# Shifting the output and layer-norm phases behind four of the seven attentions by one quarter of an item

## What was changed

The first phase step behind an attention of one key tile (cross or window) stood at the first quarter of the item that follows it. It now stands at the second quarter, for `k` = 1, 2, 4 and for samples 0 to 2 of `k` = 6. It stays for the top-16 attention (`k` = 3) and for the last sample of the last attention. Self attentions had an offset of two quarters and keep it. As LN, PROJ and MLP are counted on from the same `q`, all steps of phases 2, 3, 4, 7 and of phase 9 for samples 0 to 2 move by one quarter. No instruction is added or removed.

```diff
 for k, after in enumerate(([1], [2, 3], [4], [5, 6], [7], [8], [9])):
     for s in range(B):
         last_item = ITEMS * k + G * s + G - 1
-        q = 4 * (last_item + 1) + (2 if ATTS[k]["KT"] > 1 else 0)
+        q = 4 * (last_item + 1) + (2 if ATTS[k]["KT"] > 1 else 0 if k == 3 or last_item == N - 1 else 1)
         for p in after:
             if "post" in PHASES[p]:
                 POST[p, s] = q
```

## What the kernel has to compute

```python
# layer 0: masked self attention (rotary), masked cross attention to 77 tokens, gelu MLP
# layer 1: attention in windows of 64 tokens, cross attention over the top 16 keys, SwiGLU MLP
# layer 2: cross attention
# layer 3: self attention, cross attention, gelu MLP
h = _ln(x) * (1 + scale) + shift
q, k, v = split(h @ w_qkv + b_qkv)
attn = softmax(q @ k.T / sqrt(8))
h = (attn @ v) @ w_o + b_o
x = x + h * gate
h = _ln(x) * (1 + scale) + shift
x = x + (gelu(h @ w1 + b1) @ w2 + b2) * gate
```

## Where the time went without the edit

| | before |
|---|---|
| time, median of 3 runs | 1134.13 us (1131.9 to 1141.98) |
| the profiled execution's own time | 1126.73 us |
| its span in the profile | 1124.9 us |
| TensorE (PE) busy | 962.2 us (86%) |
| VectorE (DVE) busy | 879.7 us (78%) |
| ScalarE (ACT) busy | 715.5 us (64%) |
| GpSimd (POOL) busy | 227.2 us (20%) |
| chain that ended last | PE 53%, DVE 31%, issue 5%, ACT 5%, POOL 3%, DMA 2% |
| mean granted TensorE clock | 0.915 |

### One profiled run, no edit

One profiled execution on the slowest core, in us unless ns is written; L12 is line 12 of the kernel. 1 busy time (PEld: TensorE's weight loads), 2 busy tenths in 40 slices (PEclk: granted clock), 3 DMA queues, 4 the chain that ended last, 5 costly groups with the idle time before them and its releaser, 6 DMA issues.

```text
span 1124.9 us, 23839 instructions
## 1 busy us (share of the span) xinstructions
PE 962.2 (86%) x8047; PEld 437.5 (39%) x8047; DVE 879.7 (78%) x3403; ACT 715.5 (64%) x1309; POOL 227.2 (20%) x419
## 2 busy tenths in 40 slices
PE   7789999999889998866568687888899999988897
PEld 5223333333345565533234343443322222223445
DVE  6789998896456778899999896666789999946532
ACT  1256778777777887632225345668388888887772
POOL 3000010000111222133355653111010212011110
PEclk7599999999999999956669697999699999999998
DMA  6637514130233444302100020224232221222100
GB/s 205 182 72 253 173 58 134 50 100 21 67 95 112 134 145 145 120 1 67 50 27 20 1 67 1 88 67 155 71 114 84 69 85 40 67 67 86 48 10 20
DMA packets 85156, 94.81 MB, mean 84 GB/s; under 512 B 5964, under 2 KB 73771, under 8 KB 84907
## 3 DMA queue, kind: packets, MB, share of 16 engines
q1 hardware_dynamic: 84739, 92.75, 26.6%
q10 hardware_dynamic: 296, 0.53, 0.2%
HBM read 58.03 MB, written 38.21 MB: 86 GB/s over the span
## 4 chain that ended last, share of the span: by engine, by line
PE 53%; DVE 31%; issue 5%; ACT 5%; POOL 3%; DMA 2%; SPq 1%; DVEq 0%; POOLq 0%; ACTq 0%
PE o_bank L596 12%; PE d_bank L495 6%; DVE V L1156 6%; PE a_bank L554 4%; DVE TK L1190 4%; DVE TK L1185 4%; PE a_bank L704 3%; PE a_bank L545 3%; PE d_bank L733 3%; DVE V L1175 3%; ACT P L903 2%; DVE V8B L1180 2%; PE d_bank L653 2%; DVE XN L1270 2%; PE d_bank L607 2%
## 5 line engine op out<-in xcount | busy, mean ns | idle before, releaser
L903 ACT ACTIVATE P<-a_bank 128x512 f32<-128x512 f32 (+1 forms) x832 | 443.0, 599 | 224.4 <-PE a_bank L562 80.2
L495 PE MATMUL d_bank<-KS,QS 64*128 64x512 bf16 x512 | 182.2, 402 | 22.3 <-DVE V L1156 7.3
L1153 DVE CUSTOM_DVE_ANT_0 JUNK<-d_bank,SHARE 128x512 bf16<-128x512 f32 x256 | 163.7, 686 | 19.7 <-PE d_bank L495 16.8
L1156 DVE TENSOR_REDUCE V<-d_bank 128x1 f32<-128x512 f32 x256 | 159.9, 682 | 12.5 <-PE d_bank L495 11.6
L1534 POOL CAST MP<-V 128x16 bf16<-128x16 f32 x112 | 34.9, 312 | 601.3 <-DVE V L1162 207.6
L596 PE MATMUL o_bank<-P,VW 128*18 128x512 f32 (+3 forms) x1536 | 154.6, 499 | 0.0
L545 PE MATMUL a_bank<-QS,KS 64*128 64x512 bf16 x512 | 139.9, 384 | 5.0 <-ACT P L903 2.9
L1162 DVE TENSOR_REDUCE V<-d_bank 128x4 f32<-128x308 f32 x192 | 81.8, 470 | 56.5 <-PE d_bank L504 56.5
L495 PEld LDWEIGHTS d_bank<-KS,QS 64*128 64x128 bf16 x512 | 43.6, 95 | 160.5 <-DVE V L1156 62.1
L504 PE MATMUL d_bank<-KC,QS 64*128 64x77 bf16 x1024 | 56.5, 208 | 52.7 <-DVE TK L1185 46.0
L911 ACT ACTIVATE MTS<-a_bank 128x512 bf16<-128x512 bf16 x112 | 67.3, 601 | 32.9 <-PE a_bank L513 32.4
(11 more groups left out here) (170 smaller groups left out, 1668.9 us busy)
## 6 DMA issues: line engine op xcount, KB each, us to landing
QS<-q_scr SPq DMA_DIRECT2D x112, 256.0 KB, 3.3
q_scr<-PARTS SPq DMA_DIRECT2D x28, 384.0 KB, 2.5
KS<-k_scr SPq DMA_DIRECT2D x32, 256.0 KB, 3.2
q_scr<-PARTS SPq DMA_DIRECT2D x28, 256.0 KB, 3.0
KS<-kw_scr SPq DMA_DIRECT2D x16, 256.0 KB, 4.6
q_scr<-PARTS SPq DMA_DIRECT2D x28, 128.0 KB, 3.0
k_scr<-PARTS SPq DMA_DIRECT2D x8, 384.0 KB, 3.1
W<-in_wts SPq DMA_DIRECT2D x8, 320.0 KB, 4.9
```

What stands on the lines that cost most here:

```text
L495: mm = pe.matmul(o[:, :], query_of(n, h)[:, qt * PT:qt * PT + PT], key_of(n, h), start=True, stop=True)
L903: act.activation(P[0:KP, i % 2, h, :], a_bank[t % 4][0:KP, :], ACT_EXP, scale=SCALE).then_inc(a_drained, 1)
L1153: mm = dve.tensor_tensor_reduce(JUNK[:, c % 2, :], ps[:, :], MASKN[:, qt, :], 1.0, LOW, ALU.add, ALU.max, o)
L1156: mm = dve.tensor_reduce(o, ps[:, :], AX.X, ALU.max)
```

## On the chip

Faster: a run takes 0.73% less time than it did.

The changed kernel takes 1124.61 us (median of 15 runs, 1115.0 to 1129.67), beside 1132.68 us for the kernel before (15 runs, 1126.5 to 1141.98). The ratio is 0.9927 with a 95% interval of 0.9905 to 0.9949, so 8.3 us less, with an interval of 5.8 to 10.8 us.

The account below looks back on a forecast made before the run. The prediction took TensorE, with short stops, to bound the kernel where the change acts. Of 10.7 us of stops that can vanish it counted half as given back: 1134.1 - 5.3 = 1128.8, rounded to 1129 us, range 1115 to 1138 us.

Parts of the forecast that it names:

- The stops that can vanish are 10.7 us: In front of line 635, TensorE's waits for VectorE's divided output that the change can remove: about 7 + 2 + 1.7 us.
- I count half of it as given back: Projection, turn of the normed rows and next projections meet other attention pieces, so half is lost: 10.7 / 2 = 5.3 us.
- The statistics fall behind the division, so most stops close: At sample boundaries VectorE's statistics (0.88 us) precede the division (0.43 us); one quarter later they follow, closing most line 635 stops.
- The way to the other side: Each of 15 moved boundaries gets a new 1.4 us stop while old ones vanish: 1144 us; slower by over 1%: 0.09.

## Looking back

### Why the prediction was right, and where it was not

The forecast was 1129 us (1115 to 1138), faster than before but within 1%. Measured were 1124.61 us and a ratio of 0.9927. The direction and the range held. The net gain was put at 5.3 us and measured as 8.3 us (5.8 to 10.8). Of the 4.4 us between forecast and median, 1.4 us lie in the start (1134.1 us from three runs, 1132.68 us from 15) and 3.0 us in the gain.

Two terms are used below. "k = 1", "k = 2", "k = 4" and "k = 6" are the first cross attention, the window attention, the cross attention of layer 2 and the last one, with the phases behind them. "At an equal clock" is the difference in span that remains in a fit when runs are compared at an equal time at TensorE's half clock.

**The main cause of the gain.** TensorE stops for a shorter time in front of the turn of the attention output (line 635). Before, it came to it ahead of VectorE's division and stood idle for 11.7 us in all, at 18 places; after, for 3.8 us at 10. The weight load ahead of this matmul has a gap of its own, which the trace counts beside it (32.9 us and 12.8 us for both together), but it is the matmul's gap that holds the chain up. With the turn and projection of the output moved alone, the matmul's wait fell to 8.7 us, and the kernel was 3.5 us shorter at an equal clock (raw 1128.99 us, ratio 0.9987, which the noise does not set apart from 1). With everything moved the wait was 3.8 us, and the kernel 5.3 us shorter at an equal clock.

**"The stops that can vanish are 10.7 us": too large.** The forecast halved the count for matmul and weight load. The weight load's gaps are the larger part of it, 21.2 of 32.9 us, so half is too much for the matmul: between 290 and 440 us it was 7.1 us and not 8.4. It also took in a stop of 0.56 us at 712 us, behind the top-16 attention, whose phases did not move. The matmul's gaps at the boundaries that moved add up to 8.3 us; 7.9 us vanished.

**"I count half of it as given back": the size of the net gain came out by luck as much as by the mechanism.** No row was behind the half. At an equal clock 5.3 us remain of the 7.9 us, in the raw times all of it. And it is not one stop shrunk: new stops for the normed rows opened behind k = 1 (1.5 us there before, 3.6 us after), and over the whole kernel the same wait fell from 25.1 to 18.9 us, which the forecast did not name. It also added the boundaries up as if each were worth its own stop. This step was wrong. With only the phases behind k = 1 moved, their stretch was 3.1 us shorter, with 4.4 us less of the half clock in it, and the next one was 2.2 us longer: there TensorE's wait for the normed rows grew from 6.1 to 8.1 us and its wait for the window keys from 2.1 to 3.3 us. Moved alone, the phases of k = 1 and of k = 2 are worth 0.4 us less and 0.5 us more; together they are worth 3.1 us less. So about 3 us of the gain (some 2 us either way) come only when these two neighbouring stretches move alike. With both moved the two waits were 2.3 and 2.4 us. Why the key load comes later with k = 1 alone wasn't tested.

**"The statistics fall behind the division, so most stops close": right where they stood in front.** At the middle boundaries of k = 1 the matmul's stop was 1.73 us. With only the layer norms, projections and MLPs moved, which puts the statistics behind the division, it was 0.56 us; with only the output turn and projection moved, 1.40 us; with both, 0.23 us. So the statistics' place was worth 1.17 us and the place of the turn 0.33 us. The forecast named both, the second as the turn of the maxima that TensorE has to do first. At the boundaries of the last attention, where no statistics stood in front of the division, only the second is left, and the stop there was no more than 0.22 us each.

**The way to the other side was real, and the change takes little of it.** The forecast named new stops behind the later layer-norm steps, up to 1144 us. With the layer norms, projections and MLPs moved and the output turn and projection left in place, the kernel took 1138.16 us, ratio 1.0073: the projection's sum (1.4 us on VectorE) came in front of the normalisation of the sample before, and at three boundaries behind k = 1 TensorE waited 1.86 to 1.97 us for the normed rows (6.8 us there for 1.5 us before, more than the 4.7 us by which the stop in front of the turn got shorter). In the change both move by the same quarter and their order stays; the new stops there, six of them, are 0.35 to 0.56 us long. At an equal clock the two halves alone are 3.6 us more and 3.5 us less, together 5.3 us less: some 5 us (2 us either way) come only when both move.

**The part that the prediction did not name: the clock.** Of the 8.3 us about 5.3 us (1.1 us either way) remain at an equal clock. The rest, up to some 3 us, goes with a shorter time at the half clock: 194 us on average in the 15 runs after, 202 us in 57 runs of the kernel before. Whether this is the draw of the runs or an effect of the moved jobs is open. Against a pure draw speaks that the mean time at the half clock differs between the kernels: with the phases of k = 4 moved alone it was 194 us and with the layer norms, projections and MLPs alone 214 us, for 203 us in the runs of the kernel before beside them. Against all 57 runs of the kernel before the raw difference is 5.8 us in the medians and 7.8 us in the means. In the one pair of traces the clock weighs more: the stretch of k = 4 was 6.43 us shorter with 11.3 us less of the half clock, and with k = 4 moved alone, at the half clock for as long as before, it was 0.23 us shorter in one execution, the slowest of its 12.

### What to carry to other kernels

Where engines run fixed programs against a common counter, read for each job which result it waits for and how much independent work stands in front of it in its engine's order: here 0.33 us of maxima more in front of the turn were enough to hide the last 0.21 us of a division, and with statistics in front of the division their 1.17 us had to go as well. Move jobs that share an engine together. One half of such a shift can cost time though the whole gains (3.6 us more and 5.3 us less at an equal clock), and stretches that were moved one by one need not add up. Before crediting a stretch of one trace with a gain, look at its granted clock, and compare a stretch in which nothing was moved, in more than one trace. Where a wait is counted for a matmul and its weight load together, read the matmul's own.

### What the runs showed of the hardware

Runs of one and the same kernel spent quite different times at the half clock: 187 to 228 us for the kernel before (57 runs), 171 to 203 us for the changed one, and the span follows it. In the kernel before the two correlate at 0.85, which is most of the spread from 1126.5 to 1142 us. Over all kernels the price is 0.32 us of span per us at 1.2 GHz. The Trainium skill, "TensorE: Matmul & The Clock Gate", section "HAM oscillation", counts a cold penalty of half of the throttled time. These runs show less than that, 0.32; in the stretch of k = 4 the two traces differ by 6.43 us for 11.3 us, 0.57, with the moved jobs in it. In a piece of the top-16 part VectorE is busy for 51.35 of 51.52 us, and a slower TensorE is hidden behind it:

```profile
504.28:555.80 51.52, 31.38 (x237) 16.07 (x236) 51.35 (x406) 15.19 (x29) 19.62 (x26) 0.70 0.11 37
```

```profile
499.51:551.02 51.51, 33.04 (x237) 16.83 (x236) 51.34 (x406) 15.18 (x29) 19.64 (x26) 0.63 0.12 37
```

These are items 47 to 51 of the kernel before and after. The granted clock is 0.70 and 0.63, and the length is 51.52 and 51.51 us: there 7 us more at the half clock cost nothing.
